# Projection of v moved into the relative-score stage, one small denominator per group, and a second buffer for the residual input

## The diff under test

- Stage 1 no longer computes v. It stores the normalized input to DRAM (`xn_d`); the split weights of v and its bias stay in SBUF for stage 2.
- Stage 2 computes v in 25 tiles of 128 tokens: load of normalized rows (two buffers), four transposes, split, 12 matmuls, bias, store. A unit of relative scores stands before each of the first 20 tiles. The PSUM of the relative scores has one buffer instead of two.
- The denominators of all 16 heads of a group are gathered in a tile of 16 partitions, inverted once, split, and spread to 128 partitions by two matmuls for each block of heads.
- In stage 3 the residual input has two buffers and is loaded one sequence earlier; its bias add on GpSimd comes after the softmax multiply of the step. ScalarE does two heads of the exponential instead of three before it copies the transposed input.

```diff
+        xn_d = dram("xn_scratch", (B, T, D))
...
+            wv_hi = early.enter_context(nc.sbuf_tensor("p2_wv_hi", [P, DC, D], F32R))
+            wv_lo = early.enter_context(nc.sbuf_tensor("p2_wv_lo", [P, DC, D], F32R))
+            bv_row = early.enter_context(nc.sbuf_tensor("p2_bv_row", [P, D], F32))
...
+        rden, rden_hi, rden_lo = w_raw[0:NH, 1, 1, 0:GT], sb("p1_rden_hi", [NH, GT], F32R), sb("p1_rden_lo", [NH, GT], F32R)
         p_t = ps("p1_pt", [P, 2, 512])
-        p_mm = ps("p1_pmm", [P, 3, 512])
+        p_mm = ps("p1_pmm", [P, 2, 512])
         p_den = ps("p1_pden", [P, 512])
-        p_num = ps("p1_pnum", [P, 512])
+        p_bc = ps("p1_pbc", [P, 512])
+        p_num = ps("p1_pnum", [P, 2, 512])
...
+                def store_xn(g):
+                    sp.wait_ge(xn_ok, GB * (g + 1))
+                    sp.dma_start(xn_d[rows(g)].rearrange("b t d -> t b d"), xn[:]).then_inc(st_xn, DMA)
...
+                    if not (isinstance(g, int) and g + 1 >= NG):
+                        store_xn(g + 1)
...
-                    sp.wait_ge(v_ok, GB * (g + 1))
-                    sp.dma_start(v_d[rows(g)].rearrange("b t d -> t b d"), v_sb[:]).then_inc(st_v, DMA)
...
-                def denominator(g, o):
-                    act.wait_ge(den_ok, g * HG + o + 1)
+                def denominator(g):
+                    act.wait_ge(den_ok, g + 1)
+                    if first(g):
+                        act.wait_ge(s_wlo, 2)
+                    else:
+                        act.wait_ge(drec_ok, 3 * g)
+                    nc.scalar.activation(rden, p_den[0:NH, 0:GT], ACT.Identity,
+                                         bias=den_eps[0:NH, :]).then_inc(dadd_ok, 1)
+                def over_den(g, o):
+                    act.wait_ge(bc_ok, g * HG + o + 1)
                     if o >= 2 or not first(g):
                         act.wait_ge(mo_ok, g * HG + o - 1)
-                    nc.scalar.activation(den[:, o % 2, :], p_den[:, 0:GT], ACT.Identity,
-                                         bias=den_eps[:]).then_inc(dadd_ok, 1)
+                    nc.scalar.activation(den[:, o % 2, :], p_bc[:, 0:GT], ACT.Copy).then_inc(bcev_ok, 1)
...
+                def over_den(g):
+                    dve.wait_ge(dadd_ok, g + 1)
+                    nc.vector.reciprocal(rden, rden).then_inc(drec_ok, 1)
+                    dve.wait_ge(drec_ok, 3 * g + 1)
+                    if not first(g):
+                        dve.wait_ge(bc_ok, g * HG)
+                    nc.vector.tensor_copy(rden_hi[:], rden).then_inc(drec_ok, 1)
+                    dve.wait_ge(drec_ok, 3 * g + 2)
+                    nc.vector.tensor_tensor(rden_lo[:], rden, f32(rden_hi[:]), ALU.subtract).then_inc(drec_ok, 1)
                 def memory(g, o):
-                    dve.wait_ge(dadd_ok, g * HG + o + 1)
-                    nc.vector.reciprocal(den[:, o % 2, :], den[:, o % 2, :]).then_inc(drec_ok, 1)
-                    dve.wait_ge(drec_ok, g * HG + o + 1)
+                    dve.wait_ge(bcev_ok, g * HG + o + 1)
                     dve.wait_ge(num_ok, g * HG + o + 1)
                     if o == 0 and not first(g):
                         dve.wait_ge(st_m, g * DMA)
                     nc.vector.scalar_tensor_tensor(
-                        out=mo[:, :, o, :], in0=p_num[:, 0:GT].rearrange("p (b t) -> p b t", b=GB),
+                        out=mo[:, :, o, :], in0=p_num[:, o % 2, 0:GT].rearrange("p (b t) -> p b t", b=GB),
                         scalar=gate[:, 3:4], in1=den[:, o % 2, :].rearrange("p (b t) -> p b t", b=GB),
                         op0=ALU.mult, op1=ALU.mult).then_inc(mo_ok, 1)
-                def value(g, b):
-                    n = 2 * HG + b
-                    dve.wait_ge(mm_ok, NM * g + n + 1)
-                    if b == 0 and not first(g):
-                        dve.wait_ge(st_v, g * DMA)
-                    nc.vector.tensor_tensor(v_sb[:, b, :], p_mm[0:T, n % 3, :], bv_row[0:T, :], ALU.add).then_inc(v_ok, 1)
...
-                def value(g, par, b):
-                    n = 2 * HG + b
-                    free(g, n)
-                    if first(g) and b == 0:
-                        pe.wait_ge(s_wlo, 3)
-                    toks = slice(b * T, (b + 1) * T)
-                    for c in range(DC):
-                        last = mm3(nc, p_mm[0:T, n % 3, :], (xnt_hi[par][:, c, toks], xnt_lo[par][:, c, toks]),
-                                   (w_hi[:, 2, c, :], w_lo[:, 2, c, :]), c == 0, c == DC - 1)
-                    last.then_inc(mm_ok, 1)
-                def memory(g, o):
-                    sg = (sg_hi[:, o, :], sg_lo[:, o, :])
-                    if first(g) and o == 0:
-                        pe.wait_ge(s_zbd, HP + 1)
-                    pe.wait_ge(sglo_ok, g * HG + o + 1)
+                def denominator(g):
+                    pe.wait_ge(sglo_ok, (g + 1) * HG)
+                    if first(g):
+                        pe.wait_ge(s_wlo, 4)
+                    else:
+                        pe.wait_ge(dadd_ok, g)
+                    for o in range(HG):
+                        last = mm3(nc, p_den[0:NH, 0:GT], (z_hi[:, o, :], z_lo[:, o, :]), (sg_hi[:, o, :], sg_lo[:, o, :]),
+                                   o == 0, o == HG - 1)
+                    last.then_inc(den_ok, 1)
+                def numerator(g, o):
+                    if o >= 2 or not first(g):
+                        pe.wait_ge(mo_ok, g * HG + o - 1)
+                    mm3(nc, p_num[:, o % 2, 0:GT], (m_hi[:, o, :], m_lo[:, o, :]), (sg_hi[:, o, :], sg_lo[:, o, :]),
+                        True, True).then_inc(num_ok, 1)
+                def over_den(g, o):
+                    pe.wait_ge(drec_ok, 3 * (g + 1))
                     if o or not first(g):
-                        pe.wait_ge(dadd_ok, g * HG + o)
-                    mm3(nc, p_den[:, 0:GT], (zm_hi[:, 0, o, :], zm_lo[:, 0, o, :]), sg, True, True).then_inc(den_ok, 1)
-                    if o or not first(g):
-                        pe.wait_ge(mo_ok, g * HG + o)
-                    mm3(nc, p_num[:, 0:GT], (zm_hi[:, 1, o, :], zm_lo[:, 1, o, :]), sg, True, True).then_inc(num_ok, 1)
+                        pe.wait_ge(bcev_ok, g * HG + o)
+                    nc.tensor.matmul(p_bc[:, 0:GT], spread[:, o, :], rden_lo[:], start=True, stop=False)
+                    nc.tensor.matmul(p_bc[:, 0:GT], spread[:, o, :], rden_hi[:], start=False, stop=True).then_inc(bc_ok, 1)
                 def group(g, par, more):
                     for n in range(HG + 1):
                         head(g, par, n)
-                    memory(g, 0)
+                    denominator(g)
                     head(g, par, HG + 1)
-                    head(g, par, HG + 2)
-                    memory(g, 1)
-                    head(g, par, HG + 3)
-                    value(g, par, 0)
-                    memory(g, 2)
                     if more:
                         norm_t(g + 1, range(2))
-                    value(g, par, 1)
-                    value(g, par, 2)
-                    memory(g, 3)
+                    numerator(g, 0)
+                    head(g, par, HG + 2)
+                    over_den(g, 0)
                     if more:
                         norm_t(g + 1, range(2, DC))
-                    value(g, par, 3)
+                    numerator(g, 1)
+                    over_den(g, 1)
+                    head(g, par, HG + 3)
+                    numerator(g, 2)
+                    over_den(g, 2)
+                    numerator(g, 3)
+                    over_den(g, 3)
...
+        pr = ctx.enter_context(nc.psum_tensor("p2_pr", [P, HP, 512], F32))
+        p_t = [ctx.enter_context(nc.psum_tensor(f"p2_pt{n}", [P, 512], F32)) for n in range(2)]
+        p_v = [ctx.enter_context(nc.psum_tensor(f"p2_pv{n}", [P, 512], F32)) for n in range(2)]
...
+                def load_xn(t):
+                    if t < NV:
+                        if t >= 2:
+                            sp.wait_ge(t_ok, t - 1)
+                        sp.dma_start(xn[t % 2][:], xn_f[t * P:(t + 1) * P]).then_inc(ld_xn[t % 2], DMA)
+                def store_rel(n):
                     sp.wait_ge(ra_ok, QS // QB * (n + 1))
...
+                sp.wait_ge(sem("p1_st_xn"), DMA * NG)
+                for t in range(2):
+                    load_xn(t)
+                for t in range(NV):
+                    for e in units(t):
+                        if e % (QS // QB) == QS // QB - 1:
+                            store_rel(e // (QS // QB))
+                    sp.wait_ge(v_ok, t + 1)
+                    sp.dma_start(v_f[t * P:(t + 1) * P], v_sb[t % 2][:]).then_inc(st_v[t % 2], DMA)
+                    load_xn(t + 2)
+                    if t == NE - 1:
+                        for s in ("q", "k", "m"):
+                            sp.wait_ge(sem("p1_st_" + s), DMA * NG)
+                        sp.dma_start(first["qt"].rearrange("p g t -> p (g t)"), q_d[0]).then_inc(sem("p3_ld_qk"), DMA)
```

(176 more changed lines are left out.)

117 lines of the change are left out of this document (63 added, 54 removed).

## The program it belongs to

```python
h = layernorm(x)                                    # (32, 100, 512)
q, k, v = (proj(W, b) for W, b in ((Wq, bq), (Wk, bk), (Wv, bv)))   # h @ W.T + b, 16 heads of 32
scores = q k^T + einsum('bhqd,qkd->bhqk', q, rel_emb[dist])
local = softmax(scores / sqrt(32)) @ v
sigma = elu(q) + 1
global_ = (sigma @ M) / (sigma @ z + 1e-6)[..., None]    # per head, M (32 x 32), z (32)
x = x + (gate * local + (1 - gate) * global_) @ Wo.T + bo
x = x + gelu(layernorm(x) @ ctx.T) @ ctx            # per sequence, ctx (722 x 512)
x = x + experts(layernorm(x))                       # 8 experts, top 2
```

## Where the time went without the edit

| | |
|---|---|
| median of 3 runs | 1605.36 us (1605.35 to 1609.52) |
| profiled execution | 1607.65 us, its span 1605.8 us |
| mean granted TensorE clock | 0.961 |
| busy: PE, DVE, ACT, POOL | 93%, 53%, 45%, 14% |
| last store of the global part issued (end of stage 1) | 299.89 us |
| first DVE copy of relative scores (its wait for stage 1's stores ends) | 308.14 us |
| first load of relative scores issued (start of stage 3) | 369.95 us |
| DMA of the kernel | 248.19 MB, mean 155 GB/s |

### One profiled run, no edit

How to read it: one execution, slowest core, us unless ns; L and a number is a source line. 1 busy time by engine, 2 the same in 40 slices (tenths; PEclk the granted TensorE clock), 3 DMA queues, 4 the chain that set the end, 5 groups by cost and what they waited for, 6 DMA issues and landing times. The chain is left out here.

```text
span 1605.8 us, 26760 instructions
## 1 busy us (share of the span) xinstructions
PE 1489.3 (93%) x9211; PEld 1126.8 (70%) x9211; DVE 856.3 (53%) x1496; ACT 727.4 (45%) x1981; POOL 225.0 (14%) x304
## 2 busy tenths in 40 slices
PE   5999999882899999999999988899999999999998
PEld 5988999771555555555555554788888788888887
DVE  6877787543455444444444445565455454544444
ACT  4333334233677776666766764442232322223232
POOL 1000000001322223322222224310000000000000
PEclk9999999755999999999999999999999999999999
DMA  5453444496888888888888786412020100202010
GB/s 171 126 161 123 143 143 138 158 392 178 263 260 259 253 250 245 256 265 265 264 250 250 249 279 202 143 59 72 1 79 1 54 27 0 79 1 66 1 40 13
DMA packets 180020, 248.19 MB, mean 155 GB/s; under 512 B 76578, under 2 KB 105378, under 8 KB 179950
## 3 DMA queue, kind: packets, MB, share of 16 engines
q1 hardware_dynamic: 179950, 247.24, 48.3%
HBM read 180.86 MB, written 59.80 MB: 150 GB/s over the span
## 5 line engine op out<-in xcount | busy, mean ns | idle before, releaser
L1204 ACT ACTIVATE p_sc<-p_sc,p_nmax 100x100 f32<-100x100 f32 x512 | 185.6, 366 | 65.2 <-DVE p_nmax L1289 65.2
L1641 ACT ACTIVATE p_h_hi<-p_ph,p_b_col 128x512 fp32r<-128x512 f32 (+2 forms) x112 | 72.0, 643 | 296.0 <-PE p_ph L61 295.9
L1704 DVE SCALAR_TENSOR_TENSOR arena<-p_po,p_gts,arena 128x512 f32<-128x512 f32 x180 | 134.9, 750 | 113.1 <-PE p_po L61 112.4
L1463 PE MATMUL p_px<-p_cn,p_gt 128*100 128x512 f32 (+1 forms) x384 | 180.3, 607 | 0.1
L59 PE MATMUL p_ph<-p_xnt_hi,p_w_lo 128*128 128x512 f32 (+2 forms) x448 | 168.4, 376 | 7.4 <-PEq L1086 4.2
L1439 PE MATMUL p_pup<-p_ct,p_xnt 128*100 128x360 f32 (+1 forms) x512 | 164.8, 475 | 9.1 <-ACT p_xnt L1232 7.5
L60 PE MATMUL p_ph<-p_xnt_lo,p_w_hi 128*128 128x512 f32 (+2 forms) x448 | 165.8, 370 | 0.0
L61 PE MATMUL p_ph<-p_xnt_hi,p_w_hi 128*128 128x512 f32 (+2 forms) x448 | 165.8, 370 | 0.0
L1678 DVE TENSOR_TENSOR p_h_lo<-arena,p_h_hi 128x512 fp32r<-128x512 f32 (+2 forms) x112 | 71.5, 639 | 163.8 <-ACT arena L1644 163.5
L59 PE MATMUL p_po<-p_w_hi,p_h_lo 128*128 128x512 f32 x400 | 156.9, 392 | 2.1 <-DVE p_h_lo L1678 2.1
L60 PE MATMUL p_po<-p_w_lo,p_h_hi 128*128 128x512 f32 x400 | 156.0, 390 | 0.0
(11 more groups left out here) (200 smaller groups left out, 2990.1 us busy)
## 6 DMA issues: line engine op xcount, KB each, us to landing
p_ct<-in_ctx_t SPq DMA_DIRECT2D x32, 1444.0 KB, 7.9
p_cn<-in_ctx_n SPq DMA_DIRECT2D x32, 1280.0 KB
rel_scratch<-p_rs SPq DMA_DIRECT2D x10, 2000.0 KB, 11.0
p_rel<-rel_scratch SPq DMA_DIRECT2D x128, 156.2 KB
p_w_raw<-in_w SPq DMA_DIRECT2D x32, 256.0 KB, 3.1
p_xt<-in_x SPq DMA_DIRECT2D x8, 800.0 KB
q_scratch<-p_q SPq DMA_DIRECT2D x8, 800.0 KB, 3.7
p_q_all<-p_q SPq DMA_DIRECT2D x32, 200.0 KB, 3.9
```

The costliest lines, as they stand in the source:

```text
L1204: last = nc.scalar.activation(sc[:, h, :], sc[:, h, :], ACT.Exp, bias=nmax[:, h:h + 1], scale=SCALE, accum_out=sums[:, h:h + 1])
L1463: last = nc.tensor.matmul(p_x2[0:T, :], gt[0:r, c, :], cn[par][0:r, c, :], start=c == 0, stop=c == CC - 1)
L1641: nc.scalar.activation(h_hi[:, slot(e, j), 0:n], p_h[j][:, 0:n], ACT.Gelu, bias=bias)
L1704: nc.vector.scalar_tensor_tensor(out=dst, in0=p_o[u % 3][:], scalar=gts[g.par][:, t, e:e + 1], in1=acc[:, t, :], op0=ALU.mult, op1=ALU.add ...
```

## Measured

New time over old: 1.073, so slower.

The changed kernel takes 1724.8 us, the median of 4 runs (1716.56 to 1728.9), against 1605.36 us before. The ratio is 1.073, with a 95% interval of 1.0709 to 1.0751. The profiled execution of the changed kernel took 1716.56 us, the lowest of its four. Its span is 1714.8 us, 109.0 more than the 1605.8 of before.

| mark | before | after | this part |
|---|---|---|---|
| last store of the global part (end of stage 1) | 299.89 | 254.61 | -45.3 |
| first load of relative scores (start of stage 3) | 369.95 | 482.24 | +157.6 |
| first store of stage 3's output | 434.12 | 545.23 | -1.2 |
| 32nd such store | 1008.42 | 1118.46 | -1.1 |
| end of the span | 1605.8 | 1714.8 | -1.0 |

A forecast was written before the change was run, and what follows sets the result against it. The prediction took TensorE to bound stage 1 and a serial loop through the load to pace the changed stage 2. It summed 1605 - 62 + 170 - 18 to about 1695 us and predicted 1690 us, range 1640 to 1730.

The forecast's parts named there:

- The projection stage, forecast 62 us shorter: Stage 1: v's matmuls leave, a smaller denominator term comes; 7.8 us less in each of 8 groups, 62 us.
- The matmuls of v taken out of it: Stage 1: 48 matmuls of v leave each group, 0.23 us apart, 11.0 us.
- the denominator's term: Stage 1, each group: about 1.5 us for eight matmuls that spread the reciprocals, plus 1.7 us of stall.
- The stall: Stage 1: the gathered denominator needs all four blocks at once; 1.7 us a group allowed for it.
- The spreading matmuls: Stage 1: eight matmuls added to each group to spread the reciprocals, about 1.5 us.
- The relative-score stage, forecast 170 us longer: Stage 2: v returns as a serial loop through the load, 9.3 us a tile; about 240 us against 70.
- The term that was too large: Stage 2: 8 us for stage 1's stores and 8 us around the ends, on top of the tiles.
- The clock did swing: Stage 2: idle between tiles swings TensorE's clock; a tile about 8 or 11 us, 9.3 expected.
- the saturated DMA: Stage 2: DMA at share 1.02 was the old bound and no longer is after the change.
- The sequence stage, forecast 18 us shorter: Stage 3: TensorE's 57.6 us of waiting for GpSimd's product shrinks; 32.8 in the start-up stay, 18 us taken off.
- the largest term: Stage 2: v's work as a serial loop adds 170 us.
- the two smaller ones: Stage 1 gets 62 us shorter, and stage 3 gets 18 us shorter.

## Looking back

### Why the prediction was right in direction and range, and where its terms missed

**The main cause.** The kernel got 7% slower because v's matmuls moved from a stage where they followed each other without a gap into a loop that waits for one DMA round trip for every tile of 128 tokens. SyncE issues the load of the normalized rows for tile t+2 only after it has waited for v of tile t, and TensorE needs these rows for the transposes ahead of the matmuls of t+1. The relative-score stage thus went from 70.1 to 227.6 us, 9.03 us a tile, with TensorE waiting 51.3 us for these loads. With this one load issued before the wait for v, and nothing else changed, the stage took 154.2 us, a tile 5.87 us, the wait fell to 9.2 us, and the kernel took 1649.8 instead of 1724.8 us. So 75 us of the 119 lost are this order of instructions. The other 44 remain with it mended. Moving v as such then neither gains nor costs: 88 us leave the first stage (eight groups at 11.04) and the second is 84 us longer than before. What remains belongs to the reworked first stage, mostly to the new denominator: with v put back into the first stage, and the small denominators and the second residual buffer kept, the kernel took 1647.6 us, while the second residual buffer alone took 1608.1. The difference is about 40 us, and eight groups at 4.86 us more are 39.

**The projection stage, forecast 62 us shorter, measured 45.3.** The matmuls of v taken out of it were forecast at 11.0 us a group and measured 11.04. The step that failed is the size of the denominator's term: 3.2 us a group were allowed, 1.5 for eight matmuls and 1.7 for a stall, and 4.86 were measured with v put back. That is 13 of the 17 us missing. The stall was as forecast (waits of the changed kernel from 54 to 234 us, six groups: total us, times, longest):

```profile
PE p_pden L59 <- DVE p_sg_lo L780: 10.1, 6, 1.7
```

10.1 us in six groups are 1.68 each. The spreading matmuls were the error. They have 16 rows of weights, and the forecast priced them like the full ones, which start 0.18 us apart. The timeline of the changed kernel shows a pair of them (L915, L916) between full matmuls:

```profile
225.50 0.34 PE L60 MATMUL p_pnum<-p_sg_lo,p_m_hi 128*128 128x400 f32 x1
225.68 0.34 PE L61 MATMUL p_pnum<-p_sg_hi,p_m_hi 128*128 128x400 f32 x1
225.97 0.43 PE L915 MATMUL p_pbc<-p_rden_lo,p_spread 16*128 16x400 f32 x1
226.25 0.34 PE L916 MATMUL p_pbc<-p_rden_hi,p_spread 16*128 16x400 f32 x1
226.51 0.45 PE L59 MATMUL p_pmm<-p_xnt_hi,p_w_lo 128*128 128x400 f32 x1
226.80 0.35 PE L60 MATMUL p_pmm<-p_xnt_lo,p_w_hi 128*128 128x400 f32 x1
226.99 0.34 PE L61 MATMUL p_pmm<-p_xnt_hi,p_w_hi 128*128 128x400 f32 x1
```

From 225.68 to 226.80 there are four intervals between starts, 1.12 us, where full matmuls need 0.73 (0.18 each: 226.80 to 226.99). Each of the four is 0.26 to 0.29 us: 1.12 less the two full matmuls' 0.37 is 0.75 us a pair, about 3.0 us in four pairs, and 3.0 + 1.7 is close to the measured 4.86. What the rows show is a loss of about 0.1 us in each of the four intervals around a pair with 16 rows; its cause they don't show. That the lost PSUM buffer or the new order holds the small rest wasn't tested.

The other missing part is in the first group, which got 1.5 us shorter and not 6.2. The timeline of the changed kernel:

```profile
31.44 0.70 PE L59 MATMUL p_pmm<-p_xnt_hi,p_w_lo 128*128 128x400 f32 x1 [6.53 <-ACT p_q L669]
```

Before the change the idle time in this place was 1.10 us. The load of v's weights landed at 26.2 instead of 22.7 us, ScalarE took it before the first outputs of q, and with two PSUM buffers for the heads instead of three TensorE stood still for 6.53 us. How this divides between the missing third buffer and the later load wasn't tested. The forecast gave this no term.

**The relative-score stage, forecast 170 us longer, measured 157.6.** The loop was read rightly from the diff, link by link: reading out v 0.68 us (measured 0.69), two issues of 0.4, a landing forecast at 3.1 (2.8 in the median, 3.7 in a tile behind a large store), transposes and matmuls. A tile was forecast at 9.3 us between two clocks, and was 9.03. The term that was too large is the rest: 16 us were allowed for the first stage's stores and the ends. They and 25 tiles at 9.3 make 248 us, where the forecast wrote about 240; the stage took 227.6, of which 25 tiles at 9.03 are 225.8. The clock did swing, 0.71 to 0.93 in windows of 40 us, and it followed from the waits: with the load in time the same matmuls ran at 1.00. The Trainium skill, in "TensorE: Matmul & The Clock Gate", section "HAM oscillation — how this bites in real kernels", describes a loop whose waits for a load bring the clock down again in each turn, so that the next matmuls start slow. By that page the clock is part of the price of an unhidden load, and the trace agrees, though not for each turn: in the tile after 2.27 us of idle time the matmuls started 0.43 us apart at a clock of 0.50, in the one after 1.45 us 0.23 apart at 1.00. The prediction's remark that the saturated DMA had been the old bound of the stage was only half of it. TensorE was busy for 10.00 of 10 us there as well (320 to 330 us of the kernel before); it stood still only at the end, while the last stores drained at a DMA share of 1.02 (355 to 365 us). Those idle 10 us and more are far less than the 88 us of v's matmuls. With most of the waits for the loads gone, stage 3 starts at 408.4 us with v in this stage and at 407.8 with v in the first.

**The sequence stage, forecast 18 us shorter, measured 1.1.** The step that failed is that 18 of the 25 us that TensorE waited for GpSimd's product outside the start-up would come off the end. The wait did go, and the next one stood right behind it: with this part of the change alone, TensorE's wait for GpSimd between 450 and 850 us fell from 15.5 to 0, its wait for the load of v rose from 3.5 to 20.7, the 31 steps took 574.3 us as before, and the kernel 1608.1 us.

**The sum.** The forecast was 1605 - 62 + 170 - 18, about 1695 us, with 1690 as its figure. The profile has -45.3 + 157.6 - 3.3, that is +109.0, and the timed median lies at +119; the 10 us between the two belong to none of the terms. Two misses had one direction, a gain forecast too large, 34 us together, and stage 2 gave 12 back. The range of 1640 to 1730 held the time of 1724.8 with 5 us to spare, which is luck in part: the largest term and its mechanism were right, the two smaller ones were not.

### What to carry to other kernels

Before work is moved into a stage with idle engines, follow one turn of its loop through the queue that issues its DMAs: a load that stands behind a wait for the result of the same turn puts a round trip into every turn, and two buffers don't help, since the second stands unused. Issue the load as soon as its buffer is free, ahead of every wait for results; the Trainium skill says the same in "DMA: Bandwidth & Descriptors", section "Rules for kernel authors" (issue early, compute, wait late), and here it was worth 75 us. A removed wait is worth no more than its distance to the next one: look which load or engine arrives second before counting the wait as gain. And on an engine that doesn't bound, a shorter operation is worth nothing: here three reciprocals of 2.65 us less on VectorE in each group were bought with about 4.9 us more on TensorE.

### What the runs showed of the hardware

- A unit of relative scores (20 matmuls with 32 rows of weights, 40 records) didn't get faster with the clock. Before the change the units followed each other every 2.34 us at clock 0.50 (VectorE's copies at 317 to 352 us). With the load of the normalized rows issued early it took from 319.82 to 322.35, 2.53 us, at clock 1.00.
- With these matmuls alone on TensorE the clock stayed down: before the change it was 0.50 from 310 to 350 us with TensorE busy for the whole time. With v's matmuls and transposes of 128 rows between them, and the load issued early, it was 1.00 from 264 to 384 us.
- The reciprocal on VectorE took 2.64 us for 16 partitions by 400 elements and 2.65 us for 128 by 400. So the small denominator's gain on VectorE is in the number of reciprocals, one instead of four, and not in their size.
